# One-hots for a token sort, made in runs of four 16-bit numbers instead of batch by batch, and the unit counts read earlier

**Profiler page.** The page is one execution under the profiler, slowest core; times in us unless marked ns, Lnnn a source line. Parts: engine busy times, 40 slices in busy tenths (PEclk is TensorE's granted clock), DMA queues, the critical chain, the costliest instruction groups (busy, mean ns, idle before and its releaser), DMA issues.

```text
span 173.8 us, 3939 instructions
## 1 busy us (share of the span) xinstructions
PE 150.1 (86%) x1099; PEld 129.2 (74%) x1099; DVE 115.7 (67%) x400; ACT 83.1 (48%) x205; POOL 107.3 (62%) x130
## 2 busy tenths in 40 slices
PE   0896998888899497578799999999999999999980
PEld 0685897776574243223799999999999999999970
DVE  3186899988867899913666786666776687442430
ACT  2234777775510300023776767767666667434310
POOL 0335548886546000077877777777877878777772
PEclk9999999999999879957999999999999999999998
DMA  5899999952340370012222212222110119511110
GB/s 165 247 317 288 307 331 420 415 247 47 83 114 10 77 174 4 2 31 52 50 47 50 59 36 62 52 49 47 48 45 30 49 69 356 184 55 47 57 45 20
DMA packets 8029, 20.82 MB, mean 120 GB/s; under 512 B 2262, under 2 KB 2658, under 8 KB 7363
## 3 DMA queue, kind: packets, MB, share of 16 engines
q1 hardware_dynamic: 5828, 16.12, 28.9%
q0 software_dynamic: 2176, 4.40, 9.8%
HBM read 14.15 MB, written 4.39 MB: 107 GB/s over the span
## 4 chain that ended last, share of the span: by engine, by line
POOL 36%; issue 28%; DVE 16%; ACT 5%; DMA 4%; SPq 4%; PE 3%; POOLq 2%; DVEq 0%; ACTq 0%
POOL out_rows L435 18%; POOL rows L428 17%; ACT prob L492 5%; DMA xs<-in_x 4%; DVE bn L644 3%; DVE banks L615 2%; DVE x L649 1%; PE banks L995 1%; DVE bn L594 1%; SPq L324 1%; DVE x L635 1%; PE banks L982 1%; DVE nmax L620 1%; DVE bmat L861 1%; PE banks L1003 1%
## 5 line engine op out<-in xcount | busy, mean ns | idle before, releaser
L428 POOL DMA_INDIRECT rows<-x_rows,gather_at x34 | 36.7, 1079 | 27.5 <-DVE gather_at L868 17.5
L435 POOL DMA_INDIRECT out_rows<-rows,scatter_at x34 | 39.5, 1161 | 10.6 <-issue 10.6
L1081 PE MATMUL banks<-hthi,whi 128*128 128x256 f32 x120 | 35.2, 293 | 1.9 <-DVE htlo L900 1.9
L891 DVE TENSOR_TENSOR u<-banks,sa 128x512 f32<-128x512 f32 x34 | 23.5, 692 | 17.1 <-PE banks L1083 11.9
L1083 PE MATMUL banks<-htlo,whi 128*128 128x256 f32 x120 | 34.0, 283 | 0.0
L1082 PE MATMUL banks<-hthi,wlo 128*128 128x256 f32 x120 | 33.9, 283 | 0.0
L1104 PE MATMUL banks<-w2s,u 128*128 x272 | 33.6, 276 | 0.3 <-issue 0.3
L1104 PEld LDWEIGHTS banks<-w2s,u 128*128 128x128 f32 x272 | 31.9, 192 | 0.5 <-issue 0.5
L907 DVE TENSOR_TENSOR wlo<-w1s,whi 128x1024 fp32r<-128x1024 f32 x15 | 18.4, 1225 | 14.4 <-ACT whi L546 8.9
L554 ACT ACTIVATE sa<-banks 128x512 f32<-128x512 f32 x30 | 17.9, 597 | 19.0 <-DVE u L891 10.9
L1003 PE MATMUL banks<-warm 128*128 128x512 bf16 x89 | 24.3, 435 | 1.2 <-issue 1.2
(11 more groups left out here) (113 smaller groups left out, 224.6 us busy)
## 6 DMA issues: line engine op xcount, KB each, us to landing
w1s<-in_w SPq DMA_DIRECT2D x4, 1024.0 KB, 16.9
x_rows<-x SPq DMA_DIRECT2D x16, 132.0 KB
xs<-in_x SPq DMA_DIRECT2D x8, 256.0 KB, 7.2
w2s<-in_w SPq DMA_DIRECT2D x1, 2048.0 KB, 23.8
wexp<-w1s SPq DMA_DIRECT2D x4, 512.0 KB, 3.4
ctxt<-in_ctx_t SPq DMA_DIRECT2D x4, 308.0 KB, 6.7
ctxk<-in_ctx_k SPq DMA_DIRECT2D x4, 308.0 KB
rows<-x_rows,gather_at POOLq DMA_INDIRECT x34, 2.8
```

The costliest lines, as they stand in the source:

```text
L428: pool.indirect_dma_start(rows[:, t, :], None, x1_rows, bass.IndirectOffsetOnAxis(gather_at[:, t:t + 1], 0)).then_inc(loaded, 16)
L435: pool.indirect_dma_start(out, bass.IndirectOffsetOnAxis(scatter_at[:, t:t + 1], 0), rows[:, t, 0:D], None, bounds_check=TOKENS - 1, oob_i ...
L891: dve.tensor_tensor(rows_u[:, odd, i * F:(i + 1) * F], ps_gate[at][:, :], sa[:, at, :], ALU.mult).then_inc(v_u, 1)
L1081: pe.matmul(to, hi[:, cols], hthi[:, odd, :], start=True, stop=False)
```

**Timings so far.**

| what | before |
|---|---|
| median of three runs | 176.88 us (175.23 to 177.78) |
| the profiled execution's own time, and its span | 175.63 us, 173.8 us |
| mean granted TensorE clock | 0.966 |
| busy: TensorE, VectorE, ScalarE, GpSimd | 150.1, 115.7, 83.1, 107.3 us |
| granted clock 70 to 75 us, 75 to 80 us, 80 to 90 us | 0.81, 0.50, 1.00 |
| share of the chain that ended last: GpSimd, issue, VectorE | 36%, 28%, 16% |

**Task.**

```python
x = x + xattn(ctx_1024, ctx_1024, layernorm(x), mask, W_merge, b_merge)
# feed-forward, on h = layernorm(x), 4096 tokens
route = softmax(h @ router_w + router_b, axis=1)
max_prob, max_ind = max(route, axis=1), argmax(route, axis=1)
for e in range(8):
    a, g = split(h @ w1[e], 2, axis=1)
    out = where(max_ind == e, silu(a) * g @ w2[e], out)
x = x + out * max_prob
```

**Modification.**

`key`, `rm` and the tokens' numbers (`value`) are held four times side by side, as fp16, and `tkey` is widened from 46 to 48. Then one comparison of VectorE makes the one-hots of 4, 8 or 16 batches, in an access pattern whose innermost four numbers lie side by side in every operand. The token's number is multiplied into the tile one-hot (`a0v`) rather than the row one-hot. `units_used` is written before the tile keys, and engines that need only it wait for one count rather than two; `unit_expert` is made after `gather_at`. The semaphores of skipped units are counted up by SyncE, in one go, rather than by each engine. TensorE reads the counts ahead of the 32 matmuls, runs 11 instead of 15 warming matmuls after them and none for a skipped unit, and the first matmul of a unit no longer waits for the low parts.

```diff
-        key = sb("key", [P, B], BF16)
-        rm = sb("rm", [P, B])
+        key = sb("key", [P, B, RUN], FP16)
+        rm = sb("rm", [P, B, RUN], FP16)
...
+        def count_unused(eng):
+
+            for one in (a_whi, a_hg, a_ht, v_wlo, v_htlo, v_y, p_ht, p_y):
+                eng.sem_inc(one, 1)
+            for two in (a_sa, v_u, p_a, p_gate):
+                eng.sem_inc(two, 2)
...
+            def row_one_hots(b, b1):
+                dve.wait_ge(v_rm, 1)
+                dve.wait_ge(v_bf, 6)
+                dve.tensor_tensor(in_runs(bmat, b, b1), repeated(row_no[:], b, b1, P // RUN), runs_of(rm, b, b1, P // RUN), ALU.is_equal).then_inc(v_bm, 1)
+
+            def compare_tiles(b, b1):
+                dve.tensor_tensor(in_runs(a0, b, b1), repeated(tkey[:], b, b1, TRUN), runs_of(key, b, b1, TRUN), ALU.is_equal).then_inc(v_a0, 1)
+
+            def give_values(b, b1):
+                dve.wait_ge(v_a0, 1 if b == 0 else 2)
+                dve.wait_ge(v_bf, 6)
+                dve.tensor_tensor(in_runs(a0v, b, b1), in_runs(a0, b, b1), runs_of(value, b, b1, TRUN), ALU.mult).then_inc(v_a0v, 1)
...
+            dve.tensor_copy(units_used[:], uend[:, :, E - 1]).then_inc(v_te, 1)
...
+            row_one_hots(0, 8)
...
-            dve.tensor_tensor(a0[:], tkey[:].unsqueeze(1).to_broadcast(wide), key[:].unsqueeze(2).to_broadcast(wide), ALU.is_equal).then_inc(v_a0, 1)
-            dve.tensor_copy(units_used[:], uend[:, :, E - 1]).then_inc(v_te, 1)
-            dve.wait_ge(v_bf, 5)
-            dve.wait_ge(v_rm, 1)
-            for i, b in enumerate(DVE_BATCHES):
-                dve.tensor_scalar(bmat[:, b, :], row_no[:], rm[:, b:b + 1], cst[:, C_VAL + b:C_VAL + b + 1], ALU.is_equal, ALU.mult).then_inc(v_bm, 1)
...
+            for b in (0, B // 2):
+                compare_tiles(b, b + B // 2)
+                give_values(b, b + B // 2)
+                if b == 0:
+                    row_one_hots(8, 16)
+            for part in ((16, 24), (24, 28), (28, B)):
+                row_one_hots(*part)
             dve.wait_ge(p_inv, 1)
             dve.tensor_scalar(gather_at[:], ps_inv[:, 0:TPAD], float(GAP), None, ALU.add).then_inc(v_gat, 1)
...
-            pe.wait_ge(v_a0, 1)
+            used = load_units(pe)
             for b in range(B):
-                if b % 2 == 0:
-                    pe.wait_ge(v_bm, b + 2)
-                last = pe.matmul(ps_inv[:, 0:TPAD], bmat[:, b, :], a0[:, b, :], start=(b == 0), stop=(b == B - 1))
+                if b % (B // 2) == 0:
+                    pe.wait_ge(v_a0v, 2 * b // B + 1)
+                if b in OCUTS:
+                    pe.wait_ge(v_bm, OCUTS.index(b) + 1)
+                last = pe.matmul(ps_inv[:, 0:TRUN * RUN], bmat[:, b, :], a0v[:, b, :], start=(b == 0), stop=(b == B - 1))
             last.then_inc(p_inv, 1)
-            used = load_units(pe)
-            keep_clock(15, bank[3])
+            keep_clock(11, bank[3])
...
-                    pe.wait_ge(v_htlo, n + 1)
-                    pe.wait_ge(v_wlo, n + 1)
+                    pe.wait_ge(a_whi, n + 1)
+                    pe.wait_ge(a_ht, n + 1)
...
-            def no_step():
-                keep_clock(1, bank[3])
-                pe.sem_inc(p_ht, 1)
-                pe.sem_inc(p_a, 2)
-                pe.sem_inc(p_gate, 2)
-                pe.sem_inc(p_y, 1)
```

More of the change, by code:

```diff
@@ L60 @@
 GAP = HALF
-DVE_BATCHES = tuple(range(B))
+RUN = 4
+TRUN = -(-TPAD // RUN)
+OCUTS = (0, 8, 16, 24, 28, B)
 SCALE = float(1.0 / np.sqrt(np.float32(D)))
@@ L121, in build @@
         row_no = sb("row_no", [P, P], FP16)
+        value = sb("value", [P, B, RUN], FP16)
         no_row = sb("no_row", [1, ROW])
@@ L178, in build @@
         usum = sb("usum", [P, 2, NP])
-        tkey = sb("tkey", [P, TPAD], BF16)
+        tkey = sb("tkey", [P, TRUN * RUN], FP16)
         sl1 = sb("sl1", [P, E, B])
@@ L189, in build @@
         vz = sb("vz", [P, TPAD])
-        a0 = sb("a0", [P, B, TPAD], FP16)
+        a0 = sb("a0", [P, B, TRUN * RUN], FP16)
+        a0v = sb("a0v", [P, B, TRUN * RUN], FP16)
         bmat = sb("bmat", [P, B, P], FP16)
@@ L219, in build @@
         l_w1s = sem("l_w1s")
-        s_rows = sem("s_rows")
+        s_rows, s_unused = sem("s_rows"), sem("s_unused")
         p_xt, p_cc, p_s, p_g, p_o = (sem(n) for n in ("p_xt", "p_cc", "p_s", "p_g", "p_o"))
@@ L233, in build @@
         v_chain, v_zero = sem("v_chain"), sem("v_zero")
-        v_a0, v_rm, v_bm, v_gat, v_sca, v_te = (sem(n) for n in ("v_a0", "v_rm", "v_bm", "v_gat", "v_sca", "v_te"))
+        v_a0, v_a0v, v_rm, v_bm, v_gat, v_sca, v_te = (sem(n) for n in ("v_a0", "v_a0v", "v_rm", "v_bm", "v_gat", "v_sca", "v_te"))
         g_rows = [sem(f"g_rows{i}") for i in range(NQ)]
@@ L257, in load_units @@
         def load_units(eng):
-            eng.wait_ge(v_te, 2)
+            eng.wait_ge(v_te, 1)
             return (eng.value_load(units_used[0:1, 0:1], min_val=PMIN, max_val=NP),
@@ L275, in where_used, with step_of @@
                     part(u)
-        def step_of(eng, used, u, step, skip):
+        def step_of(eng, used, u, step):
             if 0 <= u < OPT:
@@ L282, in step_of @@
                     step(u)
-                with eng.Else():
-                    skip()
             else:
                 step(u)
+        def count_unused(eng):
[3 more added lines that the diff above has]
+                eng.sem_inc(two, 2)
         def is_pair(u):
@@ L373, in _ @@
                                  group(x1, g)[at:at + P // 2]).then_inc(s_rows, 16)
-            sp.wait_ge(v_bf, 5)
+            sp.wait_ge(v_bf, 6)
             sp.dma_start(x1_rows[GAP:GAP + 1, :], no_row[:]).then_inc(s_rows, 16)
             used = load_units(sp)
+            for u in range(OPT):
+                with sp.If(used[0] < NP - u):
+                    count_unused(sp)
+            sp.sem_inc(s_unused, 1)
+            sp.wait_ge(v_te, 2)
             for u in range(NP, UNITS):
@@ L448, in last_singles @@
                     last_singles(j + 1)
-                    pool.wait_ge(v_te, 2)
+                    pool.wait_ge(v_te, 1)
                 with pool.Else():
@@ L457, in _ @@
             pool.wait_ge(v_sca, 1)
+            pool.wait_ge(s_unused, 1)
             for u in range(NP):
@@ L562, in step @@
             def step(newest):
+                if newest <= OPT:
+                    act.wait_ge(s_unused, 1)
                 k = newest - 2
+                if k + 2 <= OPT:
+                    act.wait_ge(v_te, 2)
                 if k + 2 < NP:
@@ L575, in step @@
                     where_used(act, used, k + 2, scale_rows)
-            def no_step():
[L578 to L581, removed]
             for newest in range(0, UNITS + 2):
-                step_of(act, used, newest, step, no_step)
+                step_of(act, used, newest, step)
         @block.vector
@@ L736, in _ @@
                     dve.tensor_copy(row_no[:], cst[:, C_IOTA:C_IOTA + P]).then_inc(v_bf, 1)
+                    dve.tensor_copy(value[:], cst[:, C_VAL:C_VAL + B].unsqueeze(2).to_broadcast([P, B, RUN])).then_inc(v_bf, 1)
                 stage(k - 1, inverse_sum)
@@ L800, in after, with runs_of, repeated, in_runs @@
                 dve.wait_ge(v_chain, max(counts))
+            def runs_of(t, b, b1, n):
+                return t[:, b:b1, :].unsqueeze(2).to_broadcast([P, b1 - b, n, RUN])
+            def repeated(t, b, b1, n):
+                return t.rearrange("p (n r) -> p n r", r=RUN).unsqueeze(1).to_broadcast([P, b1 - b, n, RUN])
+            def in_runs(t, b, b1):
+                return t[:, b:b1, :].rearrange("p b (n r) -> p b n r", r=RUN)
+            def row_one_hots(b, b1):
[8 more added lines that the diff above has]
+                dve.tensor_tensor(in_runs(a0v, b, b1), in_runs(a0, b, b1), runs_of(value, b, b1, TRUN), ALU.mult).then_inc(v_a0v, 1)
             dve.memset(units[:, :, E:E + 1], 0.0).then_inc(v_zero, 1)
+            dve.memset(tkey[:, TPAD:TRUN * RUN], -1.0).then_inc(v_zero, 1)
             dve.memset(pre[:, 0, 0:1], 0.0).then_inc(v_zero, 1)
@@ L808, in _ @@
             flat = pre[:].rearrange("p e b -> p (e b)")
-            dve.wait_ge(v_zero, 2)
+            dve.wait_ge(v_zero, 3)
             c_pre = mark(dve.tensor_tensor_scan(flat[:, 1:E * B], ps_cnt[:, 0:E * B - 1], cst[:, C_KEEP + 1:C_KEEP + E * B],
@@ L842, in _ @@
             after(c_jt)
-            c_key = mark(dve.scalar_tensor_tensor(key[:], emin[:], float(B), jt[:], ALU.mult, ALU.add))
-            dve.scalar_tensor_tensor(rm[:], jt[:], -float(P), slot[:], ALU.mult, ALU.add).then_inc(v_rm, 1)
+            runs = [P, B, RUN]
+            c_key = mark(dve.scalar_tensor_tensor(key[:], emin[:].unsqueeze(2).to_broadcast(runs), float(B), jt[:].unsqueeze(2).to_broadcast(runs),
+                                                  ALU.mult, ALU.add))
+            dve.scalar_tensor_tensor(rm[:], jt[:].unsqueeze(2).to_broadcast(runs), -float(P), slot[:].unsqueeze(2).to_broadcast(runs),
```

(35 more changed lines are left out.)

**Predicted.** The prediction took gather_at's readiness to set the end, through GpSimd's gathers and scatters, with TensorE limiting once VectorE was faster. Warming to 67.49 us, 1.25 and up to 2.1 put the write 3.0 us earlier: 173.8 us, range 171.5 to 175.8.

**Effect.** New time over old: 0.9735, so faster.

The changed kernel took 171.02 us (median of five runs, 170.39 to 173.75) against 176.88 us (five runs, 175.23 to 177.94); the ratio is 0.9735, 95% interval 0.9671 to 0.9799, so by the ratio some 4.7 us came off (3.6 to 5.8). Ratios use fast runs alone, while the profiles after (173.75 us), of the one-hots alone and with more warming fell in slower runs of their kernels. In the profile after the granted clock was 0.96 over the first 40 us, against 1.00 before, and the sort began 1.6 us later.

A forecast was written before the change was run, and what follows sets the result against it.

The forecast's parts named there:

- GpSimd's chain sets the end: GpSimd's gathers and scatters, from 74.36 to 171 us with pauses of 0.3 to 0.5: gather_at's readiness sets the end.
- The big comparisons run faster than the old pace of 1.15 ns a number: VectorE's one-hots: nine large instructions over 7,168 numbers a partition, expected faster than 1.15 ns because operands have neighbouring 16-bit numbers.
- the saving by the prediction's own terms: VectorE at the old pace: 8.2 us against about 9.4, with 0.4 for wider keys and early count; write 0.9 earlier.
- an estimate of 4.4 us for the nine: VectorE's nine large one-hot instructions at double speed on 16-bit SBUF operands: about 4.4 us.
- TensorE then limits: Before the index write, TensorE's warming, count load and 32 matmuls set the pace: write near 70.9 us, 3.0 earlier.
- an early load of the counts at 1.25 us: TensorE, after warming ends at 67.49 us: loading the counts early costs the 1.25 us of idle seen before later warming.
- 32 matmuls at up to 2.1 us: TensorE before the index write: 32 matmuls at the pace of four in 0.26 us take up to 2.1 us.
- VectorE's own term: VectorE's one-hots before the index write: about 9.4 us before, about 4.4 at double speed, 0.4 for keys and count.
- TensorE's start of the units counts for nothing behind GpSimd: TensorE before the units: eight of 19 warming matmuls (6.68 us) go; counted as nothing behind saturated GpSimd.
- The way to be slower: VectorE's comparisons stay at old rate, TensorE's first units at half clock cost some 5 us: 179 us; slower, chance 0.05.
- The 179 us: Whole kernel's time if comparisons gain little and two units of 24 matmuls at half clock cost some 5 us.

**Why the prediction was right in direction and too cautious in size.**

The main cause of the 4.7 us: VectorE makes the one-hots in 4.70 us instead of about 8.7, because all operands of the big comparisons hold neighbouring 16-bit numbers, and the index list (`gather_at`) is ready 4.5 us sooner (10.27 us after the counting matmuls instead of 14.79); GpSimd's run of gathers and scatters carries that to the end. Of the 4.5 us, the new one-hots without the rest of the change gave 4.1, and the rest of the change with the old one-hots 0.5. With the same instructions reading one number four times instead of four copies, the kernel took 0.9943 of the time before instead of 0.9735, and the index list was 3.78 us later. So the neighbours are shown to be needed; that the numbers must also be 16 bits wide no run tested.

Step by step:

- **GpSimd's chain sets the end, so the readiness of the index list is what counts: right.** From the first gather to the last scatter it took 94.5 to 96.3 us in all eight profiles, whatever was changed ahead of it. Across the kernels the time followed the first gather: 0.5 us sooner gave 1.2 us (the old one-hots with the rest of the change), 2.6 gave 2.6 (the new one-hots alone), 4.1 gave 4.9 (the new one-hots, the counts early for GpSimd alone) and 4.5 gave 4.7 (the whole change).
- **The big comparisons run faster than the old pace of 1.15 ns a number: right.** They took 0.59 ns. (At the old pace the saving by the prediction's own terms, 9.4 less 8.2 less 0.4, was 0.8 us rather than 0.9.) The Trainium skill's page "VectorE: DVE Perf Modes" (section "The perf-mode tier table (the rule you actually need)") led to an estimate of 4.4 us for the nine, and the trace agrees with 4.70. The page "Vector Engine (DVE) Microarchitecture Reference" of the Trainium skill (section "5.1 Performance modes — why throughput varies by op and dtype") says that a two-source instruction reading one 2-byte element 16 times ran at single pace; the kernel that read one number four times agrees, with 1.21 us against 0.68 for 1,024 numbers.
- **TensorE then limits, and puts the index write at 70.9 us, 3.0 us earlier: wrong, and the failing step.** VectorE stayed the limit, and the 3.0 us measured 4.5. The forecast had nothing overlap between the counts and the first gather, and put three things of TensorE in a row: the warming matmuls, an early load of the counts at 1.25 us, and 32 matmuls at up to 2.1 us. Already in the profile before, those matmuls ran two by two while VectorE wrote, and the index write followed VectorE's last one-hot by 0.35 us; after, by 0.37. The load left TensorE idle for 1.24 to 1.25 us wherever it stood behind the 32 matmuls. Put ahead of them, behind 30 warming matmuls, it left none in two of the profiles. The 0.28 us of the profile after are put down to VectorE, and stand there as well where the load comes behind the 32 matmuls. So the load was worked off while the warming ran. And 16 of the 32 matmuls took 0.57 us in a row, about half of what was charged. VectorE's own term, 9.4 us before less the 4.70 measured and the 0.4 charged for wider keys and the early count, gives 4.3 us. That the index write stands at 70.92 us in the profile after is chance, since that sort began 1.6 us later. The page "TensorE: Matmul & The Clock Gate" of the Trainium skill (section "Architectural detail: the array is 16× 32×32, not 1× 128×128") speaks of a queue of 64 instructions before TensorE, which would allow such an overlap; no run here shows that depth.
- **TensorE's start of the units counts for nothing behind GpSimd: right as far as can be measured, but for GpSimd the early counts are needed.** With the old one-hots and the rest of the change, TensorE began the first unit 2.6 us sooner after the index write, and the kernel took 0.9933: 1.2 us less, of which 0.5 are the earlier index write and 0.7 stay unexplained. With the new one-hots but the counts written late, GpSimd began gathering 1.96 us after the index write instead of 0.51, and the kernel took 0.9854; with the counts early for GpSimd alone it took 0.972, the same as the whole change, though TensorE started 2.1 us later. The two intervals overlap; the delay of the first gather is read from the traces. The prediction had not seen that the counts' 3 us of loading and branching, hidden before, would come into the open once the one-hots were faster. How late they came there was set by where that experiment wrote them.
- **The way to be slower, comparisons at the old rate and first units at half clock: half of it came true, and no loss can be seen from it.** The comparisons were faster, but in the two profiles of the changed kernel the first unit's granted clock was 0.63 to 0.69. In the profile after, the unit's first matmul came 2.4 us sooner after the index write (6.66 us instead of 9.04), and its 24 took 5.1 us instead of 2.9 from first to last start, so that the last came 11.7 us after the index write, against 11.9 before. With 24 instead of 11 warming matmuls the clock was 1.00 in the first unit, and the time was 0.974, the same. The 179 us did not follow from its own terms: 176.9 us, less 0.9 saved and with 5 lost, is 181.

The sum gave 173.8 us, and the median of 171.02 us lies just below the range's lower end of 171.5; by the ratio, 0.9735, the time would be 172.2 us and inside.

**What to carry to other kernels.**

When one operand was repeated by a step of zero in the innermost dimension, a 16-bit comparison ran at about half the pace (1.10 ns a number instead of 0.59): four copies side by side, which cost 0.2 us more to write on the path here, gave it back. Before a stage on the path is made shorter, look for what hides behind it (a count to be loaded, branches, a flag) and move that too, or the wait changes its name. What an engine's read of a count costs in a quiet place (1.25 us here) is not its cost in a busy one (none, behind 30 warming matmuls): look whether the engine has work to run meanwhile. And before terms are added up in a row, look in the profile whether they already overlap.

**What the runs showed of the hardware that was not expected.**

- Two 16-bit operands and a 16-bit result with neighbouring innermost numbers took 0.59 ns a number on VectorE; one of them with an innermost step of zero took 1.13 us from start to start for 1,024, or 1.10 ns.
- A row one-hot over 128 fp16 numbers with two scalars from fp32 tiles took 0.22 us from start to start, 1.7 ns a number; eight of them in one comparison took 0.60 us instead of 1.78.
- GpSimd needed 2.97 us from the end of the write that it waited for to its first gather: 1.3 us for two loads of counts, 0.7 for a row of branches, and 0.85 without a cause in the profile. TensorE was idle for 1.24 to 1.25 us over two such loads behind the 32 short matmuls, and in two profiles not at all behind 30 warming matmuls.
- TensorE's clock stood at 1.00 from 70 to 75 us after and fell to 0.63 in the next 5 us, after 3.11 us without a matmul; with 24 warming matmuls instead of 11 it stood at 1.00 there, and at 0.66 in the 5 us before.
